# A mixture-of-experts tail: three items of one token tile moved ahead of the sorted blocks, and the final adds moved to VectorE

## The edit

The first three of tile 15's sixteen items (experts 0 to 2) go between the dense items in front and the first block; thirteen stay behind the blocks. The wait ahead of the read-backs of chunks 1 to 3 counts correspondingly fewer items behind the blocks (one instead of four). GpSimd's final adds are gone: VectorE makes all eight. Four of them (chunks 0 and 1) stand one at a time at the ends of its steps TOTAL - 5 to TOTAL - 2. Then, after its loop, come the two adds of chunk 2, the final sum of tile 15, and the two adds of chunk 3. The store of tile 15 is issued ahead of the store of chunk 3 instead of last.

```diff
+LATE_FROM = 3
 BLOCKS = TS * TOPK + E - 1
-ITEMS = ([(n, e) for e in range(E) for n in EARLY_DENSE] + [(None, t) for t in range(BLOCKS)]
-         + [(n, e) for e in range(E) for n in LATE_DENSE])
-FIRST = E * len(EARLY_DENSE)
+ITEMS = ([(n, e) for e in range(E) for n in EARLY_DENSE] + [(n, e) for e in range(LATE_FROM) for n in LATE_DENSE]
+         + [(None, t) for t in range(BLOCKS)] + [(n, e) for e in range(LATE_FROM, E) for n in LATE_DENSE])
+FIRST = E * len(EARLY_DENSE) + LATE_FROM * len(LATE_DENSE)
...
                 for c in range(CHUNKS):
                     if c == 1:
-                        sp.wait_ge(s_G2, AFTER + FIN_EXPERTS)
+                        sp.wait_ge(s_G2, AFTER + FIN_EXPERTS - LATE_FROM)
...
                 for c in range(CHUNKS):
-                    if c < CHUNKS - 1:
-                        sp.wait_ge(s_padd, 2 * c + 2)
-                    else:
-                        sp.wait_ge(s_add, 2)
+                    if c == CHUNKS - 1:
+                        dense_out(NT - 1)
+                    sp.wait_ge(s_add, 2 * c + 2)
                     sp.dma_start(k.out_v[:, CHUNK * c:CHUNK * (c + 1), :], fin(c, 0)).then_inc(s_out, 16)
-                dense_out(NT - 1)
...
-                for c in range(CHUNKS - 1):
-                    pool.wait_ge(s_fin[c], 16 * SUMS)
-                    for a in range(1, SUMS):
-                        nc.gpsimd.tensor_tensor(fin(c, 0), fin(c, 0), fin(c, a), ALU.add).then_inc(s_padd, 1)
-                        pool.wait_ge(s_padd, 2 * c + a)
...
+                SUM_STEPS = tuple(range(TOTAL - 5, TOTAL - 1))
+
+                def sum_added(c, a):
+                    if a == 1:
+                        dve.wait_ge(s_fin[c], 16 * SUMS)
+                    else:
+                        dve.wait_ge(s_add, (SUMS - 1) * c + a - 1)
+                    nc.vector.tensor_tensor(fin(c, 0), fin(c, 0), fin(c, a), ALU.add).then_inc(s_add, 1)
...
-                    if s == TOTAL - 3:
-                        c = CHUNKS - 1
-                        dve.wait_ge(s_fin[c], 16 * SUMS)
-                        for a in range(1, SUMS):
-                            nc.vector.tensor_tensor(fin(c, 0), fin(c, 0), fin(c, a), ALU.add).then_inc(s_add, 1)
-                            dve.wait_ge(s_add, a)
+                    if s in SUM_STEPS:
+                        c, a = divmod(SUM_STEPS.index(s), SUMS - 1)
+                        sum_added(c, a + 1)
+                for a in range(1, SUMS):
+                    sum_added(CHUNKS - 2, a)
                 for n in LATE_DENSE:
                     dense_sum(n)
+                for a in range(1, SUMS):
+                    sum_added(CHUNKS - 1, a)
```

More of the change, by code:

```diff
@@ L1262, in moe_stage @@
         s_add = b.sem("f_add")
-        s_padd = b.sem("f_padd")
         s_out = k.stored
```

## What the kernel has to compute

```python
x = x + _L0_xattn_ref(_layernorm(x), ctx_512, ...)
x = x + _L0_attn_ref(_layernorm(x), ...)
x = x + _L0_ffn_ref(_layernorm(x), ...)

# _L0_ffn_ref, h = x.reshape(T, d)
scores = jax.nn.softmax(h @ gate_w.T, axis=-1)
topk_w, topk_idx = jax.lax.top_k(scores, K)          # K = 6 of E = 16
cw = cw.at[jnp.arange(T)[:, None], topk_idx].add(topk_w)
for e in range(E):
    g = h @ w_gate[e].T
    u = h @ w_up[e].T
    out = jax.nn.silu(g) * u @ w_down[e].T
    y = y + cw[:, e:e + 1] * out
```

## Where the time went without the edit

| what | value |
|---|---|
| time, median of 3 runs (lowest to highest) | 569.41 us (568.41 to 574.07) |
| profiled execution: time, span | 570.23 us, 568.5 us |
| TensorE busy | 493.1 us (87%) |
| VectorE busy | 402.3 us (71%) |
| ScalarE busy | 337.6 us (59%) |
| GpSimd busy | 398.3 us (70%) |
| granted clock of TensorE, 342 to 356 us | 0.62 |
| granted clock, 356 to 358, 358 to 360, 360 to 362 us | 0.50, 0.74, 1.00 |
| VectorE's wait for silu in a late dense item | 0.88 us |
| last scatter issued, landed; first block loaded | 350.79 us, 353.55 us, 355.66 us |
| last indirect add issued; first read-back issued | 538.40 us, 542.32 us |
| read-backs of chunks 1 to 3: first issued | 544.78 us |
| GpSimd's six final adds, 128x768 each | 548.53 to 559.97 us, 1.8 us to 1.9 us each |
| VectorE's final sum of tile 15, start and duration | 565.95 us, 0.42 us |
| store of tile 15 issued, time to landing | 566.39 us, 1.7 us |

### Its profile

How to read it: one execution, slowest core, us unless ns; L and a number is a source line. 1 busy time by engine, 2 the same in 40 slices (tenths; PEclk the granted TensorE clock), 3 DMA queues, 4 the chain that set the end, 5 groups by cost and what they waited for, 6 DMA issues and landing times.

```text
span 568.5 us, 13261 instructions
## 1 busy us (share of the span) xinstructions
PE 493.1 (87%) x3953; PEld 434.9 (76%) x3953; DVE 402.3 (71%) x1155; ACT 337.6 (59%) x771; POOL 398.3 (70%) x441
## 2 busy tenths in 40 slices
PE   2787999988687888639999991999999999999997
PEld 2456777766354556629999991999999999999996
DVE  5577777786999996177888871677777777667655
ACT  2477566645588887443555540476777766677532
POOL 4632858496688899787777776177777777777833
PEclk9789999989999898857999996899999999999999
DMA  9889970000000000035576723487877777787585
GB/s 315 362 271 329 325 234 3 2 1 1 2 1 2 1 1 1 1 145 192 193 223 231 240 110 116 130 151 137 147 141 140 139 142 143 136 148 112 69 289 176
DMA packets 53122, 78.18 MB, mean 138 GB/s; under 512 B 4928, under 2 KB 46016, under 8 KB 52672
## 3 DMA queue, kind: packets, MB, share of 16 engines
q1 hardware_dynamic: 36784, 54.26, 30.7%
q0 software_dynamic: 15984, 22.03, 20.3%
q10 hardware_dynamic: 288, 1.05, 0.5%
HBM read 35.26 MB, written 42.06 MB: 136 GB/s over the span
## 4 chain that ended last, share of the span: by engine, by line
PE 36%; POOL 14%; issue 5%; DMA 1%; DVE 1%; POOLq 0%; ACT 0%
POOL slots L1356 12%; PE psA L1486 6%; PE psA L1489 6%; PE psA L1487 6%; PE psT L1453 4%; PE psT L1451 3%; PE psY L1506 2%; PE psY L1507 2%; PE psY L1508 2%; PE psY L1509 2%; PE psY L1510 2%; POOL w_experts L1350 1%; POOL w_experts L1375 1%; DMA slots<-h_rows,slot 0%; DVE w_experts L1788 0%
## 5 line engine op out<-in xcount | busy, mean ns | idle before, releaser
L1367 POOL DMA_INDIRECT sums<-x_tok,ids x87 | 134.1, 1542 | 53.8 <-ACT x_tok L1581 38.4
L1574 ACT ACTIVATE sg<-psA 128x176 f32<-128x176 f32 x151 | 48.0, 318 | 106.9 <-PE psA L1489 106.9
L1749 DVE TENSOR_TENSOR hp_lo<-psT,hp_hi 128x512 fp32r<-128x512 f32 (+1 forms) x151 | 86.6, 573 | 27.1 <-ACT hp_hi L1568 15.1
L1356 POOL DMA_INDIRECT slots<-h_rows,slot x72 | 73.3, 1018 | 22.5 <-issue 21.6
L1568 ACT ACTIVATE hp_hi<-psT 128x512 fp32r<-128x512 f32 (+1 forms) x151 | 76.8, 509 | 18.2 <-PE psT L1453 15.7
L1486 PE MATMUL psA<-w_experts,hp_lo 128*128 x238 | 77.7, 327 | 0.0
L1489 PE MATMUL psA<-w_experts,hp_hi 128*128 x238 | 77.4, 325 | 0.0
L1487 PE MATMUL psA<-w_experts,hp_hi 128*128 x238 | 77.2, 324 | 0.0
L1453 PE MATMUL psT<-ident,act 128*128 128x128 f32 x302 | 58.0, 274 | 1.1 <-DVE act L1740 1.1
L1737 DVE SCALAR_TENSOR_TENSOR act<-psA,share,sg 128x128 f32<-128x128 f32 x87 | 30.5, 351 | 37.5 <-ACT sg L1574 37.2
L539 POOL TENSOR_SCALAR kbd<-k_sb,headmask 128x512 f32<-128x512 f32 x32 | 21.9, 704 | 38.9 <-ACT k_sb L730 38.8
(11 more groups left out here) (276 smaller groups left out, 1496.0 us busy)
## 6 DMA issues: line engine op xcount, KB each, us to landing
slots<-pad_row SPq DMA_DIRECT2D x1, 12528.0 KB, 41.0
x_tok<-slots SPq DMA_DIRECT2D x87, 144.0 KB, 2.7
w_stage<-in_expert_w_dram SPq DMA_DIRECT2D x16, 608.0 KB, 4.1
w_experts<-sums SPq DMA_DIRECT2D x9, 384.0 KB, 6.6
sums<-pad_row SPq DMA_DIRECT2D x2, 1664.0 KB, 13.3
wg_raw<-in_w_gate_dram SPq DMA_DIRECT2D x1, 2048.0 KB, 14.7
x_tok<-in_x_dram SPq DMA_DIRECT2D x1, 1536.0 KB, 10.2
sums<-x_tok SPq DMA_DIRECT2D x1, 1536.0 KB, 6.2
```

What stands on the lines that cost most here:

```text
L1356: pool.indirect_dma_start(out=k.slots, out_offset=bass.IndirectOffsetOnAxis(ap=slot[:, n, j:j + 1], axis=0), in_=hrow[:, n, :], in_offset= ...
L1367: pool.indirect_dma_start(out=k.sums[t % SUMS], out_offset=bass.IndirectOffsetOnAxis(ap=ids[:, t % IDS:t % IDS + 1], axis=0), in_=y[t % YB ...
L1574: nc.scalar.activation(sg[m % 2], psGU[m % 2][:, 0:FE], ACT.Silu).then_inc(s_sg, 1)
L1749: nc.vector.tensor_tensor(hp_lo[:, buf, first:, :], psT[buf][:, first:, :], hp_hi[:, buf, first:, :].bitcast(F32), ALU.subtract).then_inc( ...
```

## Expected

TensorE was taken to set the end except in the pause ahead of the first block and the tail. Of 5.3 us moved into the pause about 2.3 survive: 569.4 less 2.3 is 567.1 us, range 565.0 to 569.6.

## On the chip

The edit hardly moved the run time (-0.49%).

The changed kernel takes 568.0 us (median of 20 runs, 564.95 to 570.51) where the kernel before takes 570.76 us (median of 20 runs). The ratio is 0.9951, with a 95% interval of 0.9932 to 0.9969: about 2.8 us, or half a per cent. The forecast was 567.1 us, 2.3 us less than the 569.4 us known then (a median of three runs). So the gain came out 0.5 us larger than forecast, and the time itself 0.9 us above it, because the kernel before took 1.35 us more over 20 runs than over the first three. The profiled executions have spans of 566.5 us after and 568.5 us before.

A forecast was written before the change was run, and what follows sets the result against it.

The forecast's parts named there:

- The gap: TensorE's pause ahead of the first block: GpSimd's scatters set its end; three items fill 5.34 us, about 7.4 us stay idle.
- All later work then comes 5.34 us earlier: Behind TensorE's pause ahead of the first block: all work moves forward by the three items put into it, 5.34 us.
- The read-backs start earlier too, are done before they are used, and cost nothing: Read-backs of the sums in the tail: they start earlier, land before VectorE needs them, and add no time.
- slow adds: Strongest way to no gain: all eight VectorE adds take 1.33 us, costing 1.5 us between items, 1.4 in the tail; 570.0 us.
- The adds between the items: VectorE's last steps: four adds, one per step, fill its 0.88 us of waiting almost exactly; 0.7 us counted as regained.
- The tail: Behind the items: last low part near 558.9, four more adds end near 563.3, store lands 2.5 us later, end at 566.2.
- Slow restart spared: TensorE after the pause ahead of the first block: a shorter gap might avoid the half-clock restart, worth about 1.4 us.

## Looking back

### Why the prediction was right, and where a step of it was wrong

**Main cause.** The change gains 2.8 us (ratio 0.9951) because three items of 1.78 us run in a pause of TensorE that was there anyway, and because VectorE's adds were placed so that the tail, shorter by these items, did not have to wait for data. The pause ahead of the first block went from 12.73 us to 6.89 us. Neither part gains alone. With the items moved and the adds as before, the ratio was 1.0002: VectorE waited 4.46 us, until 557.49, for the last of the four chunks in which the three sums are read back from DRAM. With the adds moved and the items as before, it was 1.0047. Counted from the first block to the end, the terms are: 5.34 us for the items, 0.9 us for the two adds that no longer fill one step, and 3.46 us lost behind the last low part (VectorE's piece of work ahead of TensorE's last matmuls), a gain of 2.78 us.

**The gap: right.** The forecast let GpSimd's scatters set the start of the blocks and put 5.34 us of work into the wait, with 7.4 us left idle and the slow restart kept. The trace shows 6.89 us left (7.44 us with the items moved alone), the first block at the same place but for a drift of the early stages, and matmuls at half clock until about 360. With six items in front the pause was 2.21 us. The pause is filled item by item.

**"All later work then comes 5.34 us earlier": wrong.** The forecast had everything behind the pause come earlier by the three items. But they were moved from behind the blocks into the pause, and the pause still ends when the first block is loaded. The first block, all 87 blocks, the last indirect add and the read-backs stay where they were (last indirect add at 539.25 us, before 538.40; first read-back issued at 542.95, before 542.32). Only what stands behind the blocks got shorter. The sum came out nearly right all the same, because it needed only the end of the items behind the blocks, and that does come three items earlier. It misled about the read-backs, as the next paragraph tells.

**"The read-backs start earlier too, are done before they are used, and cost nothing": the start wrong, the rest right for another reason.** They start where they did, and the tail moved towards them. What keeps VectorE from waiting is the order of the adds: chunks 0 and 1 in the last steps, chunks 2 and 3 behind the loop. Chunk 3's first add stands at 561.57 us. With the items moved alone the last read-back had landed 16.2 us after the first was issued; from that, an estimate for the changed kernel is 559.2 us, 2.4 us before the use. With the items moved alone chunk 3's adds came up in the third-last step, and the wait of 4.46 us, with 1.24 us for a clock that fell meanwhile, took back the whole gain. The forecast of no wait thus came out right by luck, since the reason that it gave doesn't hold. This is the risk the prediction should have named as its strongest. It named slow adds instead, and the 570.0 us that it worked out for them lay outside its own range (up to 569.6 us); VectorE's adds took 0.95 us each with GpSimd silent.

**The adds between the items: right, a size off.** The forecast counted 0.7 us as regained; it was 0.9 us here and 1.0 us with the adds moved alone. An add takes 0.95 us and VectorE's wait in a step was 0.86 us; the items with an add follow each other at 1.77 us, as those without do.

**The tail: right.** The forecast had the last low part done near 558.9, the last add ended near 563.3 and the end at 566.2. Measured: 559.46, 563.52 and 566.5, in a run whose blocks began 0.8 us later. Counted from the low part, the end was forecast 7.3 us later and came 7.04 us later. These 0.2 to 0.3 us and the 0.2 us of the adds between the items are the 0.5 us by which the gain was forecast too small. With the four adds behind the loop left out, the time from the last low part to the end fell from 7.04 to 4.02 us. So these 3.0 us, more than half of the 5.34 us that the items gave, are the price of VectorE's order.

**Slow restart spared: no.** The forecast allowed about 1.4 us for a shorter pause that would spare it, and did not count on it. TensorE ran at the half-clock level after a pause of 12.73 us (before), of 6.89 us (three items in front) and of 2.21 us (six items in front) alike.

### What to carry to other kernels

Work moved into a wait shortens only the stretch that it was taken from; events tied to the end of the wait keep their times, so ask for each wait of the shortened part whether what it waits for moved as well. Before an engine's work is moved to another engine's queue, count what then stands behind its last critical instruction: here four adds there put 3.0 us onto the end. And two changes that lose or gain nothing alone can gain together, so test each part alone before you call one of them the cause.

### What the runs showed of the hardware

TensorE's granted clock fell within a pause of only 2.21 us (357.30 to 359.51), in the kernel with six items in front. It had been at 1.00 until then, with TensorE busy. The columns are window, length, busy time and count of PE, PEld, DVE, ACT, POOL, granted clock, DMA share, GB/s:

```profile
356.00:358.00 2.00, 1.30 (x9) 1.01 (x8) 1.14 (x5) 0.48 (x2) 0.00 (x0) 1.00 0.05 18
358.00:360.00 2.00, 0.49 (x3) 0.49 (x4) 0.26 (x2) 0.00 (x0) 0.00 (x0) 0.82 0.80 225
360.00:362.00 2.00, 2.00 (x10) 2.00 (x10) 0.71 (x2) 0.60 (x1) 0.00 (x0) 0.50 0.90 251
```

These are its two levels, 1.00 (2.4 GHz) and 0.50 (1.2 GHz). The Trainium skill (TensorE: Matmul & The Clock Gate, What's actually happening) names the same two, and the trace agrees: a matmul of 352 columns took 0.50 us at 361.49 and 0.32 us at 356.50, and the next one started 0.29 us and 0.16 us behind it. A second pause of the same kernel, 2.80 us up to 554.00, was followed by 0.50 as well.

VectorE's adds of 128x768 took 0.95 us while GpSimd was silent. Where the start of one overlapped the end of an add of GpSimd's, it took longer (the kernel before: durations of the two adds in ns, lowest, median, highest; the one with the items moved alone: the two adds in its chain, start and duration):

```profile
L1788 DVE TENSOR_TENSOR w_experts<-w_experts x2: 957/1176/1396, 559.4 to 560.8; 128x768 f32<-128x768 f32 x2
```

```profile
557.49 1.70 DVE w_experts L1789
...
559.21 0.97 DVE w_experts L1789
```

The first took 1.40 us with an overlap of 0.6 us, and 1.70 us with one of 0.9 us; the second, without an overlap, took 0.96 and 0.97 us. DMA traffic alone is not the cause: in the changed kernel adds took 0.95 us between 554 and 556 us, while 396 GB/s were moved. The Trainium skill (GPSIMD Engine Reference, Specifications) says that GpSimd shares its SBUF interfaces with VectorE and contends with instructions that have two SBUF inputs. The trace agrees: these adds have two.
